# Products copied out of PSUM by ScalarE before VectorE multiplies them, with sums in longer batches

### What is the reference?

```python
e = jnp.stack([tbl_0[ids[:, 0]], ..., tbl_39[ids[:, 39]]], axis=1)
p = feat_emb[:, row]
q = feat_emb[:, col]
out = jnp.einsum('bpk,epk,bpe->bp', p, kernel, q)
...
h = jnp.concatenate([z, dense_ctx], axis=1)
h = jnp.maximum(h @ W_top1 + b_top1, 0.0)
h = jnp.maximum(h @ W_top2 + b_top2, 0.0)
y = h @ W_top3
```

### What was edited?

ScalarE copies each visit's products from PSUM into a ring of five slots in SBUF (`taken`). TensorE's next products wait for that copy, and VectorE multiplies from the ring. Sums are grouped in even batches of about nine visits within each group of 32 steps (eight in most groups) in place of four, and stand eight visits after the batch's last visit. `y` has 14 slots, `diag` three. Turns of many blocks are placed right after sums. To make room in SBUF, the embeddings of the two halves share 26 slots, the first layer's weights go into the gather buffers once all blocks are turned, and the layers' outputs go into `y`.

```diff
-K_RING, RAW_RING, Y_RING, PRODS, DIAG_RING = 4, 8, 8, 3, 2
-BATCHED = 4
+K_RING, RAW_RING, Y_RING, PRODS, DIAG_RING = 4, 8, 14, 3, 3
+KEPT = 26
+OUT_RING = 5
+BATCHED = 9
-LAG = 3
+LAG = 8
 LEAD = 2
...
 def batches_of(visits):
     batches = []
-    for v, steps in enumerate(visits):
-        if not batches or len(batches[-1]) == BATCHED or steps[0] % (GROUP // 2) == 0:
-            batches.append([])
-        batches[-1].append(v)
+    for g in range(GROUPS):
+        mine = [v for v, steps in enumerate(visits) if 2 * steps[0] // GROUP == g]
+        shares = max(1, round(len(mine) / BATCHED))
+        batches += [mine[len(mine) * i // shares:len(mine) * (i + 1) // shares] for i in range(shares)]
     return batches
...
+SUMS_DUE = [batch[-1] + LAG for batch in BATCHES]
+
+def turn_due(b):
+    part, n = divmod(b, BLOCKS)
+    latest = FIRST[b] - LEAD
+    if part and n < 4:
+        return [d for d in SUMS_DUE if d <= FIRST[part * BLOCKS] - 2][n - 4]
+    with_sums = [d for d in SUMS_DUE if latest - 8 <= d <= latest]
+    return with_sums[-1] if b >= BLOCKS // 2 and with_sums else latest
...
-            sp.dma_start(w1_sb[:, :, :], w1).then_inc(small_in, 16)
...
+            sp.wait_ge(block_turned, NPARTS * BLOCKS)
+            sp.dma_start(w1_sb, w1).then_inc(w1_in, 16)
...
                 if v >= PRODS:
-                    pe.wait_ge(y_ready, v - PRODS + 1)
+                    pe.wait_ge(out_taken, v - PRODS + 1)
...
             for v in range(NVISITS):
-                while turns < NPARTS * BLOCKS and FIRST[turns] - LEAD <= v:
+                while sums < NBATCH and SUMS_DUE[sums] <= v:
+                    sum_batch(sums)
+                    sums += 1
+                while turns < NPARTS * BLOCKS and TURN[turns] <= v:
                     turn(turns)
                     turns += 1
-                while sums < NBATCH and BATCHES[sums][-1] + LAG <= v:
-                    sum_batch(sums)
-                    sums += 1
                 product(v)
...
+            def take_out(v):
+                part, steps = VISITS[v]
+                used = slice(0, PARTS[part][1] * len(steps))
+                act.wait_ge(prod_ready, v + 1)
+                if v >= OUT_RING:
+                    act.wait_ge(y_ready, v - OUT_RING + 1)
+                act.copy(taken[:, v % OUT_RING, :, used], prod[v % PRODS][:, :, used]).then_inc(out_taken, 1)
...
+            for v in range(NVISITS):
+                while groups < NPARTS * GROUPS and SUMS_DUE[last_batch(groups)] <= v:
+                    save_z(groups)
+                    groups += 1
+                while turns < NPARTS * BLOCKS and TURN[turns] <= v:
                     save_block(turns)
                     turns += 1
+                take_out(v)
...
-                dve.wait_ge(prod_ready, v + 1)
+                dve.wait_ge(out_taken, v + 1)
...
-                                  prod[v % PRODS][:, :, used].rearrange("p f (k c) -> p f k c", k=two),
+                                  taken[:, v % OUT_RING, :, used].rearrange("p f (k c) -> p f k c", k=two),
```

More of the change, by code:

```diff
@@ L91 @@
 DIAG_VISIT = [VISIT_OF[part, s] for part in range(NPARTS) for s, x in enumerate(STEPS) if x[0] == "diag"]
+SUMS_DUE = [batch[-1] + LAG for batch in BATCHES]
[6 more added lines that the diff above has]
+    return with_sums[-1] if b >= BLOCKS // 2 and with_sums else latest
+TURN = [turn_due(b) for b in range(NPARTS * BLOCKS)]
 def place(part):
@@ L126, in build @@
         raw = sb("raw", [P, RAW_RING, TPH, P])
-        emb = sb("emb", [P, HALVES, BLOCKS, HALF])
+        emb_of = sb("emb", [P, KEPT, HALF])
         diag = sb("diag", [P, DIAG_RING, 2, HALF])
@@ L130, in build @@
         y = sb("y", [P, Y_RING, 2, HALF])
+        taken = sb("taken", [P, OUT_RING, 2, HALF])
         z = sb("z", [P, HALVES, GROUPS, HALF])
-        w1_sb = sb("w1_sb", [P, GROUPS, HID1])
+        w1_sb = raw[:, :, :, :].rearrange("p r t c -> p (r t c)")[:, 0:GROUPS * HID1].rearrange(
+            "p (g n) -> p g n", g=GROUPS)
         w2_sb = sb("w2_sb", [P, HID1 // P, HID2])
@@ L136, in build @@
         b2_sb = sb("b2_sb", [P, HID2 // P])
-        h1 = sb("h1", [P, HID1 // P, HALF])
-        h2 = sb("h2", [P, HID2 // P, HALF])
-        out_sb = y[0:1, 0, :, :].rearrange("p f c -> p (f c)")
+        h1 = y[:, 0:2, :, :].rearrange("p s f c -> p (s f) c")
+        h2 = y[:, 2, :, :]
+        out_sb = y[0:1, 3, :, :].rearrange("p f c -> p (f c)")
         prod = [ctx.enter_context(nc.psum_tensor(f"prod{i}", [P, 2, HALF], F32)) for i in range(PRODS)]
@@ L147, in build @@
         small_in = sem("small_in")
+        w1_in = sem("w1_in")
         gathered = [sem(f"gathered{i}") for i in range(RAW_RING)]
@@ L156, in build @@
         y_ready = sem("y_ready")
+        out_taken = sem("out_taken")
         batch_summed = sem("batch_summed")
@@ L164, in gathers_into, with kept @@
             return 32 * sum(len(place(i // BLOCKS)[2]) for i in range(b % RAW_RING, b + 1, RAW_RING))
+        def kept(h, n):
+            return (h * BLOCKS + n) % KEPT
         block = ctx.enter_context(nc.Block())
@@ L241, in product @@
                             rows = slice(EMBED * f, EMBED * (f + 1))
-                            last = pe.matmul(acc[:, f, to], w[rows, :], emb[rows, h, n, cols], start=True, stop=True,
+                            last = pe.matmul(acc[:, f, to], w[rows, :], emb_of[rows, kept(h, n), cols], start=True, stop=True,
                                              tile_position=(EMBED * f, 0))
@@ L249, in product @@
                                 last = pe.matmul(acc[out_rows, f, to], w[rows, out_rows],
-                                                 emb[rows, h, n - 3 + 2 * f + r, cols],
+                                                 emb_of[rows, kept(h, n - 3 + 2 * f + r), cols],
                                                  start=True, stop=True, tile_position=(EMBED * f, EMBED * r))
@@ L283, in _ @@
                 sums += 1
-            pe.wait_ge(small_in, 16 * 6)
+            pe.wait_ge(small_in, 16 * 5)
+            pe.wait_ge(w1_in, 16)
             banks = [prod[i][:, f, :] for i in range(PRODS) for f in range(2)]
@@ L323, in save_block @@
                          turned[rows, 0:width]).then_inc(diag_saved, 1)
-                act.copy(emb[:, h, n, cols], turned[:, 0:width]).then_inc(emb_ready, 1)
+                if h and h * BLOCKS + n >= KEPT:
+                    was = h * BLOCKS + n - KEPT
+                    act.wait_ge(y_ready, max(v for v, (p, steps) in enumerate(VISITS) for s in steps
+                                             if PARTS[p][0] < HALF and was in STEPS[s][1:]
+                                             or STEPS[s][0] == "diag" and STEPS[s][1] - was in range(4)
+                                             and PARTS[p][0] < HALF) + 1)
+                act.copy(emb_of[:, kept(h, n), cols], turned[:, 0:width]).then_inc(emb_ready, 1)
             def save_z(i):
@@ L331, in save_z @@
                 act.copy(z[0:rows, h, g, cols], zsum[0:rows, 0:PARTS[part][1]]).then_inc(z_saved, 1)
-            turns, groups = 0, 0
-            for v in range(NVISITS + LAG + 1):
-                while turns < NPARTS * BLOCKS and FIRST[turns] - LEAD <= v:
+            def take_out(v):
[5 more added lines that the diff above has]
+                act.copy(taken[:, v % OUT_RING, :, used], prod[v % PRODS][:, :, used]).then_inc(out_taken, 1)
+            turns, groups = 0, 0
+            for v in range(NVISITS):
[3 more added lines that the diff above has]
+                while turns < NPARTS * BLOCKS and TURN[turns] <= v:
                     save_block(turns)
                     turns += 1
-                while groups < NPARTS * GROUPS and BATCHES[last_batch(groups)][-1] + LAG <= v:
-                    save_z(groups)
-                    groups += 1
+                take_out(v)
+            while groups < NPARTS * GROUPS:
+                save_z(groups)
+                groups += 1
             banks = [prod[i][:, f, :] for i in range(PRODS) for f in range(2)]
             accs = 0
-            act.wait_ge(small_in, 16 * 6)
+            act.wait_ge(small_in, 16 * 5)
             for h in range(HALVES):
@@ L366, in _ @@
                 if kind == "full":
-                    e = emb[:, h, m:m + two, cols].unsqueeze(1).to_broadcast([P, 2, two, width])
+                    e = emb_of[:, kept(h, m):kept(h, m) + two, cols].unsqueeze(1).to_broadcast([P, 2, two, width])
                 else:
```

### What did one profiled run look like?

How to read it: one execution, slowest core, us unless ns; L and a number is a source line. 1 busy time by engine, 2 the same in 40 slices (tenths; PEclk the granted TensorE clock), 3 DMA queues, 4 the chain that set the end, 5 groups by cost and what they waited for, 6 DMA issues and landing times.

```text
span 694.4 us, 12045 instructions
## 1 busy us (share of the span) xinstructions
PE 658.6 (95%) x5052; PEld 325.1 (47%) x5052; DVE 455.6 (66%) x407; ACT 71.2 (10%) x156; POOL 302.3 (44%) x324
## 2 busy tenths in 40 slices
PE   0499999999999999999999999999999999999997
PEld 0256666666566666666433333333333333334342
DVE  0257787777677777778678788788888888760000
ACT  1111010100211100100311100100000001001111
POOL 6777777332577777764777777700000000000000
PEclk9989999999999999999999999999999999999999
DMA  7133444333333334434222222311111111000000
GB/s 249 45 84 103 122 112 114 99 105 94 98 104 109 112 115 118 121 99 112 79 67 65 67 82 64 83 42 45 51 39 58 42 55 38 20 1 0 1 0 0
DMA packets 29094, 52.31 MB, mean 75 GB/s; under 512 B 8529, under 2 KB 8657, under 8 KB 28914
## 3 DMA queue, kind: packets, MB, share of 16 engines
q1 hardware_dynamic: 18802, 41.04, 18.7%
q0 software_dynamic: 10240, 10.51, 7.1%
HBM read 51.51 MB, written 0.00 MB: 74 GB/s over the span
## 4 chain that ended last, share of the span: by engine, by line
PE 93%; POOL 3%; issue 1%; ACT 1%; DMA 1%; DVE 0%
PE prod L242 51%; PE zsum L267 27%; PE prod L294 10%; PE turned L221 4%; POOL raw L206 3%; PE prod L249 2%; DMA idx<-ids 0%; ACT h L349 0%; DMA raw<-tbl,idx 0%; ACT emb L324 0%; ACT diag L322 0%; DVE y L372 0%; ACT y L353 0%
## 5 line engine op out<-in xcount | busy, mean ns | idle before, releaser
L372 DVE TENSOR_TENSOR y<-prod,emb 128x1024 f32<-128x1024 f32 (+1 forms) x392 | 443.6, 1186 | 156.3 <-PE prod L242 155.7
L242 PE MATMUL prod<-emb,kw 64*128 64x256 f32 (+1 forms) x2280 | 373.4, 465 | 0.3
L206 POOL DMA_INDIRECT raw<-tbl,idx x320 | 302.1, 944 | 148.3 <-issue 93.6
L242 PEld LDWEIGHTS prod<-emb,kw 64*128 64x128 f32 x2280 | 209.6, 188 | 149.4 <-DVE y L372 71.9
L267 PE MATMUL zsum<-y,cst 128*32 128x256 f32 (+1 forms) x2340 | 197.1, 457 | 1.5 <-DVE y L372 1.4
L267 PEld LDWEIGHTS zsum<-y,cst 128*32 128x32 f32 x2340 | 67.9, 110 | 111.0 <-issue 54.4
L322 ACT COPY diag<-turned 64x256 f32<-64x256 f32 (+1 forms) x60 | 26.2, 437 | 411.2 <-PE turned L221 411.2
L221 PE MATMUL turned<-cst,raw 128*128 128x128 f32 x160 | 32.0, 304 | 28.6 <-DMA raw<-tbl,idx 26.0
L294 PE MATMUL prod<-z,w_sb 128*128 128x512 f32 x112 | 48.6, 594 | 0.0
L221 PEld LDWEIGHTS turned<-cst,raw 128*128 128x128 f32 x160 | 16.9, 145 | 55.9 <-issue 41.3
L294 PEld LDWEIGHTS prod<-z,w_sb 128*128 128x128 f32 x112 | 21.1, 190 | 27.5 <-issue 27.5
(11 more groups left out here) (3 smaller groups left out, 0.3 us busy)
## 6 DMA issues: line engine op xcount, KB each, us to landing
kw<-kstream SPq DMA_DIRECT2D x117, 320.0 KB
raw<-tbl,idx POOLq DMA_INDIRECT x320
w_sb<-w SPq DMA_DIRECT2D x1, 1792.0 KB
w_sb<-w SPq DMA_DIRECT2D x1, 512.0 KB
idx<-ids SPq DMA_DIRECT2D x1, 160.0 KB, 2.9
cst<-consts SPq DMA_DIRECT2D x1, 95.0 KB, 2.8
z<-dense_t SPq DMA_DIRECT2D x1, 64.0 KB
w_sb<-w SPq DMA_DIRECT2D x1, 1.0 KB
```

What stands on the lines that cost most here:

```text
L206: pool.indirect_dma_start(raw[:, slot, i, EMBED * f:EMBED * (f + 1)], None, tables[field], bass.IndirectOffsetOnAxis(ap=idx[:, t, field:fi ...
L242: last = pe.matmul(acc[:, f, to], w[rows, :], emb[rows, h, n, cols], start=True, stop=True, tile_position=(EMBED * f, 0))
L372: dve.tensor_tensor(y[:, v % Y_RING, :, used].rearrange("p f (k c) -> p f k c", k=two), prod[v % PRODS][:, :, used].rearrange("p f (k c) - ...
```

### How fast was the old version?

| | |
|---|---|
| time, median of 3 runs | 694.85 us (694.5 to 695.57) |
| the profiled execution: its own time, its span | 696.16 us, 694.4 us |
| TensorE busy | 658.6 us (95%) |
| TensorE weight loads | 325.1 us (47%) |
| VectorE busy | 455.6 us (66%) |
| ScalarE busy | 71.2 us (10%) |
| GpSimd busy | 302.3 us (44%) |
| mean granted TensorE clock | 0.995 |
| chain that ended last, by line | products L242 51%, sums L267 27%, layers L294 10%, turns L221 4% |

### Faster or slower?

Run time went up by 1.8%.

The kernel after takes 706.81 us (median of 4 runs, 705.16 to 712.44), the kernel before 695.21 us beside it: a ratio of 1.0182, with a 95% interval from 1.0151 to 1.0213. The change made the kernel slower; 681 us had been forecast.

The account below looks back on a forecast made before the run. TensorE was taken to bound the kernel where the change acts. From 694.85 us, 21 us off for fewer batches, 5 us back at blocks not placed with sums and 3 us in the opening gave 681 us, range 670 to 692.

Parts of the forecast that it names:

- The step that failed: VectorE's multiply, 1.22 us from PSUM, should take no longer reading SBUF: 9.7 us for eight visits against TensorE's 10.7 us.
- the batches: On TensorE, batches of products and sums fall from 111 to 51; sixty fewer at 0.35 us save 21 us.
- what is given back without the gathers: Losses set against the saving: 5 us at blocks not placed with sums, 3 us in the opening.
- 3 us in the opening: Where TensorE waits 14.7 us for gathers, fewer batches gain nothing and put-off sums fill no holes: 3 us lost.
- 5 us for ScalarE's queue: About 18 blocks not placed with sums, at some 0.3 us each, give back 5 us.
- ScalarE's copy, put at 1.01 us: The added copy per visit, 1024 columns, estimated from 371 ns at 256 columns and 583 ns at 512.
- The strongest way to slower: ScalarE's in-order copies stall TensorE at batches and turns; 48 us back, about 720 us; chance of slower 0.11.

### Why was the prediction wrong?

**The main cause.** The kernel became slower because VectorE now reads both operands of its multiply from SBUF, and that holds up GpSimd's gathers: one takes 1403 ns in place of 944 ns in the mean, GpSimd no longer waits for a free buffer, and in the opening of the last part TensorE waits for its rows. With 136 gathers instead of 320 the changed kernel takes 685.3 us, a ratio of 0.9864 to the kernel before, where with all of them it is 1.0182: the gathers cost it 22 us. The kernel before doesn't gain from having 136 gathers (694.75 us, ratio 1.0002). It is their slowness and not their number: in the kernel before, with gathers of 944 ns, the last gather of the last part's seventh block ends at 311.9 us, in the changed kernel at 357.4 us, and the changed kernel asks for these rows at 350.0 us. The changed kernel with all gathers at 944 ns was not run; this step rests on the two traces.

**What holds the gathers up is the operand's place, not the copies.** With only the multiply's first operand moved from PSUM to SBUF in the kernel before, a gather took 1316 ns. With only a ScalarE copy of the same size, from SBUF to SBUF, added for each visit it took 944 ns. The Trainium skill, SBUF — State Buffer, section "Who interferes with whom", says that a VectorE instruction with two SBUF inputs contends with a GpSimd instruction that reads SBUF, as the second input comes through a read interface that the two share; for ScalarE's ports it lists nobody that they are shared with. The traces agree: 1.97 us beside such a multiply, 0.94 us beside one that reads PSUM, and 944 ns beside ScalarE's copies. The same section tells of a probe in which a `tensor_tensor` did not stall a transfer issued by GpSimd; for the indirect gathers here, which read their row numbers from SBUF, the measurement decides, and they are stalled.

**The step that failed.** The prediction priced the new place of the operand by VectorE's own duration, "reading SBUF, should take no longer". That was right (1220 ns, 1218 ns before) and missed the point: the price fell on an engine for which the sum had no term after the opening, and there it measured 22 us. GpSimd was 44% busy and had 51.2 us of waiting for free buffers, so it looked idle. Its cost is 320 x (1.40 + 0.30) us = 544 us of continuous work after the change, the 0.30 us being the gap before each gather, where it was 320 x (0.94 + 0.30) = 397 us.

**Right: the batches.** Sixty fewer batches were to save 21 us. Eight visits with their sums take 10.64 us, against 10.96 us in two batches of four, and with few gathers TensorE is busy for 20.7 us less than the kernel before with as few. That this falls so near to 21 us is in part luck: the granted clock was 0.988 there against 0.998, which can hide up to 0.010 x 683 = 7 us of further saving (an estimate).

**Too small, and wrong in its working: what is given back without the gathers.** 8 us were forecast, 3 us in the opening and 5 us for ScalarE's queue; with few gathers on both sides it was 4.3 us and 7.6 us, 12 us together by the waits. The 5 us had been put together from about 18 blocks that aren't turned right behind sums, at 0.3 us each. The plan has 11 such blocks, and none of them waits for ScalarE. The ten waits are at turns (TensorE's transposes of a block) that stand directly behind another turn, about 1 us each, while ScalarE copies the block before. By itself this would have left the forecast of 681 us 4 us below the measured 685.3 us. ScalarE's copy, put at 1.01 us, took 1.05 us, and three product buffers did carry runs of eight products without a loss: 7.07 us for eight visits is 8 x 0.86 + 0.20 us.

**Why slow gathers cost 22 us here and 4 us alone.** With the operand moved and all else as before, the kernel took 699.55 us, only 0.6% more. The gathers took 119 us longer in total; 46 us of that came out of GpSimd's waits for buffers (51.2 us to 5.4 us), and for the rest GpSimd ran later than before, but still ahead of TensorE: the seventh block of the last part had its last gather end at 353.5 us and was turned at 361.8 us. In the changed kernel that gather ends at 357.4 us, but TensorE, ahead through its longer batches and early turns, asks at 350.0 us, and what it has won it loses there. With the turns put back to two visits ahead of first use, the turn of that block still waits until 359.20 us, 358.93 us with the early turns. Such a hole costs twice, as the granted clock is 0.81 in that stretch (1.00 before) and two runs of eight visits take 9.75 us and 9.79 us instead of 7.14 us, 5.3 us together. The first fifty visits of the last part take 93.9 us, with 136 gathers 73.3 us: 13.8 us more waiting and 6.8 us more busy time at the lower mean clock. The early turns add about 6 us: without them the kernel takes 702.11 us.

**The strongest way to slower** was named as stalls behind ScalarE's queue, at about 720 us. It was not that: such waits are 8.9 us, against 2.6 us before.

**The sum after the fact**, from 695.2 us: 20.7 us off for batches, 11.0 us of added idle time in the opening and behind ScalarE, 22 us for the gathers give 707.5 us, against 706.8 us measured. This is bookkeeping and no further proof: all three terms come from the run with 136 gathers and so must add up. How much of the 22 us is owed to the place of the turns is known only roughly, as it acts on waits and clock alike: the difference of 6 us is known to 2 or 3 us.

### What carries over to other kernels?

When an operand of VectorE moves from PSUM to SBUF so that both lie in SBUF, price it on GpSimd as well: look for its gathers, see how long they take beside such an instruction, and set their total against the deadline of the stage that needs them. An engine at 44% with waits for free buffers may have just enough slack, and a saving on the critical engine uses up the same slack from the other side. To learn whether a change's gain is real and only hidden, thin out the suspected supply in both kernels and compare again.

### What did the runs show of the hardware that was not expected?

- An indirect gather issued by GpSimd takes 0.94 us alone or beside a multiply that reads PSUM, and up to 2.0 us beside multiplies with both operands in SBUF in the runs with all gathers. In the changed kernel with 136 gathers and every turn two visits ahead of first use one took 4.69 us; it started at 273.81 us in a run of six such multiplies back to back (271.31 to 277.68 us). The multiply itself isn't slowed: 1220 ns and 1218 ns.
- The slowing doesn't need the multiplies to be dense: in the opening, where VectorE works only now and then, single gathers of the kernel after already take 1.40 us to 1.99 us.
- ScalarE's copy of 1024 columns out of PSUM takes 1049 ns in the mean and 929 ns each (7.43 us for eight) where they run back to back, so that it nearly keeps up with TensorE's 0.86 us a visit.
